# Another static order for the local attention stage of a transformer block, with one pass of the search moved to GpSimd

**Profiler page.** One profiled execution on the slowest core, in us unless ns is written; L12 is line 12 of the kernel. 1 busy time (PEld: TensorE's weight loads), 2 busy tenths in 40 slices (PEclk: granted clock), 3 DMA queues, 4 the chain that ended last, 5 costly groups with the idle time before them and its releaser, 6 DMA issues.

```text
span 513.5 us, 7872 instructions
## 1 busy us (share of the span) xinstructions
PE 394.1 (77%) x2266; PEld 254.9 (50%) x2270; DVE 310.9 (61%) x883; ACT 273.4 (53%) x492; POOL 114.9 (22%) x156
## 2 busy tenths in 40 slices
PE   0859899679687419768688989994976869999980
PEld 0637445344343307645446555553854555666660
DVE  3454487787877684758666766775466742343223
ACT  2125367756656734853457888874575214555530
POOL 5420101000000000000344554323000034666430
PEclk9999999898989855969987999999695988999995
DMA  9960000000000000010000111100001041122104
GB/s 180 331 187 0 2 0 1 0 0 0 0 0 1 0 0 2 0 43 1 22 26 25 33 37 36 28 17 21 1 0 41 1 102 32 43 61 63 32 26 128
DMA packets 21857, 19.55 MB, mean 38 GB/s; under 512 B 6124, under 2 KB 17124, under 8 KB 21828
## 3 DMA queue, kind: packets, MB, share of 16 engines
q1 hardware_dynamic: 17472, 12.41, 8.6%
q0 software_dynamic: 3216, 6.21, 5.0%
q10 hardware_dynamic: 1140, 0.57, 0.5%
HBM read 14.06 MB, written 5.11 MB: 37 GB/s over the span
## 4 chain that ended last, share of the span: by engine, by line
PE 35%; DVE 24%; issue 15%; ACT 11%; DVEq 2%; DMA 1%; ACTq 0%; POOL 0%; SPq 0%; POOLq 0%
PE pb L1145 27%; ACT early L484 5%; PE pb L1239 4%; DVE early L801 3%; PE pb L1416 2%; DVE early L789 2%; DVE el L1073 2%; DVE early L840 2%; DVE k L796 2%; DVE s_all L848 1%; DVE kmove L779 1%; ACT el L515 1%; DVE el L1043 1%; ACT silu L593 1%; DVE kneg L781 1%
## 5 line engine op out<-in xcount | busy, mean ns | idle before, releaser
L1145 PE MATMUL pb<-w,et 128*128 x184 | 93.2, 631 | 1.2 <-ACT et L585 1.2
L381 POOL DMA_INDIRECT et<-rows_scratch,rows_from x46 | 45.9, 998 | 203.7 <-DVE rows_to L1028 154.3
L484 ACT ACTIVATE early<-s_all,kneg 128x1024 bf16<-128x1024 f32 (+1 forms) x64 | 73.7, 1151 | 16.9 <-DVE kneg L781 16.6
L1145 PE MATMUL pb<-qk,qs 128*128 128x512 f32 x128 | 66.3, 647 | 17.9 <-ACT el L461 16.7
L1073 DVE TENSOR_TENSOR el<-silu,pb 128x512 f32<-128x512 f32 x46 | 31.4, 682 | 70.0 <-ACT silu L593 70.0
L1145 PEld LDWEIGHTS pb<-w,el 128*128 128x128 f32 x368 | 47.3, 195 | 41.5 <-issue 41.5
L1145 PE MATMUL pb<-w,el 128*128 x368 | 51.8, 285 | 13.8 <-ACT el L598 8.3
L388 POOL DMA_INDIRECT y_scratch<-et,rows_to x46 | 45.2, 982 | 54.2 <-DVE et L1081 48.1
L1239 PE MATMUL pb<-ident,el 128*128 128x128 f32 x256 | 39.9, 307 | 10.6 <-DVE el L905 10.3
L1145 PEld LDWEIGHTS pb<-w,et 128*128 128x128 f32 x184 | 32.8, 199 | 28.2 <-issue 26.9
L593 ACT ACTIVATE silu<-pb 128x512 f32<-128x512 f32 x46 | 27.4, 596 | 34.9 <-PE pb L1145 34.5
(11 more groups left out here) (233 smaller groups left out, 644.9 us busy)
## 6 DMA issues: line engine op xcount, KB each, us to landing
w<-in_L_ffn_w_e_dram SPq DMA_DIRECT2D x2, 2048.0 KB, 11.3
x_sb<-y_scratch SPq DMA_DIRECT2D x16, 128.0 KB, 2.5
x_sb<-in_L_attn_x_dram SPq DMA_DIRECT2D x2, 512.0 KB, 6.2
rows_scratch<-x_sb SPq DMA_DIRECT2D x4, 256.0 KB, 2.7
out_dram<-x SPq DMA_DIRECT2D x8, 128.0 KB, 1.9
et<-rows_scratch,rows_from POOLq DMA_INDIRECT x46, 2.9
y_scratch<-et,rows_to POOLq DMA_INDIRECT x46, 2.3
silu<-in_L_ffn_w_s_dram SPq DMA_DIRECT2D x2, 256.0 KB, 4.9
```

Source lines behind the costliest of these rows:

```text
L381: pool.indirect_dma_start(out=rows_in[:, n % 4, :], out_offset=None, in_=rows_d[b], in_offset=bass.IndirectOffsetOnAxis(ap=rows_from[:, b, ...
L484: act.activation(ajunk, s_all[:, t, :], ACT.Sign, bias=col(kneg, t * 4 + r), accum_out=col(kcount, t) if r == 3 else ksum[:]).then_inc(q[" ...
L1145: return pe.matmul(out, lhsT, rhs, start=start, stop=stop)
```

**Old kernel.**

- median of 3 runs: 511.46 us (510.93 to 515.92)
- time of the profiled execution: 515.24 us
- span of the profiled execution: 513.5 us
- TensorE matmul busy: 394.1 us (77%)
- VectorE busy: 310.9 us (61%)
- ScalarE busy: 273.4 us (53%)
- GpSimd busy: 114.9 us (22%)
- mean granted TensorE clock: 0.899 of full speed

**Task.**

```python
# x: 2 batches x 1024 rows x 128, float32
h = layernorm(x) * (1 + ca) + sa
q, k, v = split(h @ local_qkv_w)                    # head dim 32
local = softmax(q @ k.T * scale) @ v                # all keys
q, k, v = split(h @ sparse_qkv_w)
scores = q @ k.T * scale
kth = top_k(scores, 102)[..., -1:]                  # the 102nd largest of 1024
sparse = softmax(where(scores >= kth, scores, NEG_INF)) @ v
mem = memory_head(h)                                # softmax over 64 slots
pred = prediction_head(h)
x = x + ga * (concat(local, sparse, mem, pred) @ warboss_w + warboss_b)
h = layernorm(x) * (1 + cb) + sb
x = x + gb * (0.5 * shared_experts(h) + 0.5 * top2_of_8_experts(h))
```

**Modification.** The local stage has a new order on TensorE, VectorE, ScalarE and GpSimd, written out as eleven laps in place of the hardware loop: a lap now holds parts of up to four row tiles (i, i-1, i-2, i-3). Each batch has semaphores of its own, and each semaphore counts tiles. The guess is held positive (kguess) in place of negated (kneg), so Sign is taken of guess minus score. The last count of the first batch's tiles writes its signs to a buffer of two bf16 tiles (under), and GpSimd multiplies the scores with them; that product takes the place of VectorE's pass that kept the scores under the guess, for all but the last row tile of the first batch. For the second batch VectorE still makes that pass, without the small negation ahead of it. The negation of the sparse row maxima is done once for all tiles, the reciprocal of the local sums is moved away from its use, and the check of the thresholds also demands that the guess was positive, with one more small instruction. The Abs pass (spread) writes to a buffer of its own.

```diff
-        kneg = sb("kneg", [P, 4 * TT])
-        kguess = sb("kguess", [P, 1])
+        kguess = sb("kguess", [P, 4 * TT])
+        silu = sb("silu", [P, 3, GRP])
+        under = silu[:, 0:2, :].rearrange("p a c -> p (a c)").bitcast(BF16).rearrange("p (a c) -> p a c", a=2)
+        sjunk = early[:, 16 * P:18 * P].bitcast(BF16)
...
@@ -365,13 +365,37 @@
             pool.memset(qs[:], 0.0).then_inc(q["qs0"], 1)
             pool.wait_ge(q["qs0"], 1)
             pool.wait_ge(q["a_qk"], NT + 2)
-            with pool.Fori(0, NT) as i:
+            padded, kept = [0] * B, [0]
+
+            def padded_queries(i, b):
+
+                pool.wait_ge(q["k_y"], kept[0])
+                padded[b] += 1
+                if i > 0:
+                    pool.wait_ge(q[f"b_sl{b}"], i)
+                    pool.wait_ge(q[f"b_sc{b}"], i)
+                for head in range(2):
+                    last = pool.tensor_copy(qs[HD * (2 + head):HD * (3 + head), b, head, :],
+                                            qk[HD * head:HD * (head + 1), i + NT * b, :])
+                last.then_inc(q[f"b_qs{b}"], 1)
+
+            def keep(t):
+
                 for b in range(B):
-                    pool.wait_ge(q["b_sc"], i * 2 + (b + 1))
-                    for head in range(2):
-                        last = pool.tensor_copy(qs[HD * (2 + head):HD * (3 + head), b, head, :],
-                                                qk[HD * head:HD * (head + 1), i + NT * b, :])
-                    last.then_inc(q["b_qs"], 1)
+                    pool.wait_ge(q[f"b_qs{b}"], padded[b])
+                kept[0] += 1
+                pool.wait_ge(q["k_c3"], t + 1)
+                if t > 0:
+                    pool.wait_ge(q["k_m2"], t)
+                pool.tensor_tensor(kwork, s_all[:, t, :], under[:, t % 2, :], ALU.mult).then_inc(q["k_y"], 1)
+
+            for i in range(0, NT + 3):
+                if 0 <= i - 3 < NT - 1:
+                    keep(i - 3)
+                if 0 <= i - 1 < NT:
+                    padded_queries(i - 1, 1)
+                if i < NT:
+                    padded_queries(i, 0)
 
...
             def spread(t):
-
-                act.wait_ge(q["k_up"], t * 4 + 1)
-                act.wait_ge(q["k_cnt"], t * 4 + 1)
-                act.activation(ajunk[:, 0:S // 2], s_all[:, t, 0:S // 2], ACT.Abs, accum_out=kabs[:]).then_inc(q["k_abs"], 1)
+                if t < NT:
+                    act.wait_ge(q["b_se0"], t + 1)
+                    act.wait_ge(q["k_abs"], t)
+                else:
+                    act.wait_ge(q["k_cnt"], t * 3)
+                    act.wait_ge(q["k_c3"], t)
+                if t > 0:
+                    act.wait_ge(q["k_up"], t * 4 - 2)
+                act.activation(sjunk if t < NT else ajunk[:, 0:S // 2], s_all[:, t, 0:S // 2], ACT.Abs, accum_out=kabs[:]).then_inc(q["k_abs"], 1)
 
             def count(t, r):
 
                 act.wait_ge(q["k_up"], t * 4 + (r + 2))
-                act.activation(ajunk, s_all[:, t, :], ACT.Sign, bias=col(kneg, t * 4 + r),
-                               accum_out=col(kcount, t) if r == 3 else ksum[:]).then_inc(q["k_cnt"], 1)
-
-            local_exp(0, 0)
-            act.wait_ge(q["mem_s"], 1)
-            act.activation(om[:], om[:], ACT.Exp).then_inc(q["mem_e"], 1)
-            local_exp(0, 1)
-            turned_local(0, 0)
-            with act.Fori(1, NT) as i:
-                act.wait_ge(q["b_sn"], i * 2 - 1)
-                spread(i - 1)
-                local_exp(i, 0)
-                count(i - 1, 0)
-                turned_local(i - 1, 1)
-                local_sum_out(i - 1, 0)
-                count(i - 1, 1)
-                local_exp(i, 1)
-                count(i - 1, 2)
-                turned_local(i, 0)
-                local_sum_out(i - 1, 1)
-                count(i - 1, 3)
-            turned_local(NT - 1, 1)
-            local_sum_out(NT - 1, 0)
-            local_sum_out(NT - 1, 1)
-            act.wait_ge(q["b_sn"], TT)
-            spread(NT - 1)
-            for r in range(4):
-                count(NT - 1, r)
+                if r == 3 and t < NT:
+                    act.wait_ge(q["s_lo"], 1)
+                    if t >= 2:
+                        act.wait_ge(q["k_c3"], t - 1)
+                        act.wait_ge(q["k_y"], t - 1)
+                act.activation(under[:, t % 2, :] if r == 3 and t < NT else ajunk, s_all[:, t, :], ACT.Sign,
+                               scale=-1.0, bias=col(kguess, t * 4 + r),
+                               accum_out=col(kcount, t) if r == 3 else ksum[:]).then_inc(q["k_c3" if r == 3 else "k_cnt"], 1)
+
+            def memory_exp():
+                act.wait_ge(q["mem_s"], 1)
+                act.activation(om[:], om[:], ACT.Exp).then_inc(q["mem_e"], 1)
+
+            for i in range(1, NT + 2):
+                if 0 <= i - 1 < NT:
+                    local_exp(i - 1, 0)
+                if 0 <= i - 2 < NT:
+                    count(i - 2, 1)
+                if i == 1:
+                    memory_exp()
+                if 0 <= i - 2 < NT:
+                    turned_local(i - 2, 1)
+                if 0 <= i - 2 < NT:
+                    count(i - 2, 2)
+                if 0 <= i - 1 < NT:
+                    spread(i - 1)
+                if 0 <= i - 1 < NT:
+                    local_exp(i - 1, 1)
+                if 0 <= i - 2 < NT:
+                    local_sum_out(i - 2, 1)
+                if 0 <= i - 2 < NT:
+                    count(i - 2, 3)
+                if 0 <= i - 2 < NT:
+                    local_sum_out(i - 2, 0)
+                if 0 <= i - 1 < NT:
+                    count(i - 1, 0)
+                if 0 <= i - 1 < NT:
+                    turned_local(i - 1, 0)
+            act.wait_ge(q["b_sn"], 1)
 
             def sparse_exp(m, s):
                 act.wait_ge(q["t_tr"], m)
...
 
             def move(t, r):
-                dve.wait_ge(q["k_cnt"], t * 4 + (r + 2))
+                dve.wait_ge(q["k_cnt"], t * 3 + (r + 1))
                 dve.wait_ge(q["k_up"], t * 4 + (r + 2))
-                dve.tensor_scalar(kmove[:], ksum[:], float(S - 2 * AIM), kstep[:, 0:1], ALU.add, ALU.mult).then_inc(q["k_u"], 1)
+                dve.tensor_scalar(kmove[:], ksum[:], -float(S - 2 * AIM), kstep[:, 0:1], ALU.add, ALU.mult).then_inc(q["k_u"], 1)
                 dve.wait_ge(q["k_u"], t * 3 + (r + 1))
-                dve.scalar_tensor_tensor(col(kneg, t * 4 + (r + 1)), kmove[:], DAMP[r], col(kneg, t * 4 + r), ALU.mult,
+                dve.scalar_tensor_tensor(col(kguess, t * 4 + (r + 1)), kmove[:], DAMP[r], col(kguess, t * 4 + r), ALU.mult,
                                          ALU.add).then_inc(q["k_up"], 1)
 
             def keep(t):
 
                 dve.wait_ge(q["k_up"], t * 4 + 5)
-                dve.tensor_scalar(kguess[:], col(kneg, t * 4 + 3), -1.0, None, ALU.mult).then_inc(q["k_th"], 1)
-                dve.wait_ge(q["k_th"], t + 1)
-                dve.scalar_tensor_tensor(kwork, s_all[:, t, :], kguess[:, 0:1], s_all[:, t, :], ALU.is_lt,
+                dve.scalar_tensor_tensor(kwork, s_all[:, t, :], col(kguess, t * 4 + 3), s_all[:, t, :], ALU.is_lt,
                                          ALU.mult).then_inc(q["k_y"], 1)
 
 
@@ -801,7 +841,7 @@
                 dve.match_replace(kwork, k16[:, 0:8], kwork, NEG).then_inc(q["k_r"], 1)
...
+                dve.wait_ge(q["k_c3"], t + 1)
                 dve.wait_ge(q["k_m2"], t + 1)
                 dve.scalar_tensor_tensor(kpick[:], krank[:], col(kcount, t), k16[:], ALU.is_equal, ALU.mult,
...
@@ -809,8 +849,10 @@
             def full_search(b):
 
                 dve.wait_ge(q["thr_r"], NT * (b + 1) + 1)
-                dve.tensor_scalar(kpick[:, 0:NT], thr[:, NT * b:NT * (b + 1)], 0.0, None, ALU.is_gt, ALU.add,
-                                  accum_out=kfound[:]).then_inc(q["k_good"], 1)
+                step(dve.tensor_scalar(kpick[:, NT:2 * NT], kguess[:].rearrange("p (t r) -> p t r", r=4)[:, NT * b:NT * (b + 1), 3],
+                                       0.0, None, ALU.is_gt))
+                dve.scalar_tensor_tensor(kpick[:, 0:NT], thr[:, NT * b:NT * (b + 1)], 0.0, kpick[:, NT:2 * NT], ALU.is_gt,
+                                         ALU.mult, accum_out=kfound[:]).then_inc(q["k_good"], 1)
                 dve.wait_ge(q["k_sum"], b + 1)
                 dve.tensor_scalar(kflag[:], bank_of(7)[0:1, 511:512], -1.0, float(S), ALU.mult, ALU.add).then_inc(q["k_flag"], 1)
                 dve.wait_ge(q["k_flag"], b + 1)
...
                 dve.tensor_scalar(s_all[:, t, :].rearrange("p (a c) -> p a c", a=2), pb[1][:, :, :], SCALE, None,
-                                  ALU.mult, ALU.max, accum_out=col(smax, t)).then_inc(q["b_se"], 1)
-                dve.wait_ge(q["b_se"], n + 1)
-                dve.tensor_scalar(col(snmax, t), col(smax, t), -1.0, None, ALU.mult).then_inc(q["b_sn"], 1)
-
-            def tile(i, kept=True):
-
-                local_scores(i, 0)
-                guess(i - 1)
```

(139 more changed lines are left out.)

**Forecast.** The prediction took the local stage to be bound by the order of work between engines, with no engine full. Sum: 511.5 - 19 (six laps) - 1.5 (second batch's searches) = 491 us, 8 times in 10 within 484 to 499.

**Outcome.** Faster: a run takes 5.5% less time than it did.

The changed kernel took 484.82 us (484.09 to 486.19), the kernel before 513.69 us (510.93 to 515.94) beside it: a ratio of 0.9452, 95% interval 0.9421 to 0.9483. The profiled execution has a span of 483.2 us (513.5 before), and TensorE's mean granted clock was 0.911 (0.899 before). The forecast was 491 us within 484 to 499; the measured time lies 0.8 us above the lower bound.

What follows compares the result with a forecast made beforehand.

Steps and rivals of the forecast that it cites:

- That the stage was bound by its order, not by an engine: Local stage: no engine is full; the rest is order, one PSUM pair going round three engines twice a lap, 4.2 us each.
- The lap, forecast at 12.4 us: Steady lap of the local stage: all three engines fed, 12.4 us with semaphore hops, in place of 15.57.
- Six laps: Local stage, third lap to the eighth: 6 x 3.2 = 19 us removed, all on the path.
- The product on GpSimd hides: Local stage: GpSimd's product, estimated at 2.9 us, fits the roughly 5 us between one tile's second maximum and the next's first.
- the change takes the pass off VectorE, so a lap needs less: Local stage: keeping pass (1.28 us) and negations leave VectorE, which then needs about 10.9 us a lap.
- The end of the stage: Emptying the local stage's pipeline: old end 24 us, new three laps of about 11, 7 and 6 us; even within 3.
- Behind the stage: Second batch's searches: each loses one small VectorE instruction, 1 to 2 us in all; each search's check gains one.
- The clock: Local stage laps: TensorE will idle less, so its clock is expected to stay up; no size given.

**Why the forecast of 491 us was right in direction and its saving too small.**

**The main cause.** The local stage took 28.8 us less (131.5 to 102.7 us from the first score pass to the flag of the threshold check), about two thirds of it by its new order and one third by the hardware loops written out. A steady lap (one row tile of both batches) went from 15.6 to 11.80 us. Two kernels between the old and the new were measured. With the old order kept and only the hardware loops written out, a lap took 13.91 us, the stage 121.8 us and the kernel 501.2 us. With the new written-out order and the keeping pass (the one that keeps the scores under the guess) left on VectorE, a lap took 11.72 us, the stage 103.3 us (59.01 to 162.32) and the kernel 485.5 us. So of 28.8 us the written-out loops give 9.7, the order with its small savings (merged negations, no sign flip ahead of the pass) 18.5, and the move of the pass to GpSimd 0.6, less than the runs can tell apart. The parts are counted in this sequence, the loops written out first, from one profiled execution of each kernel; the order and the small savings were not measured apart.

**That the stage was bound by its order, not by an engine: right.** Before, VectorE was busy 12.47 us of 15.57, TensorE 11.51 and ScalarE 9.81; the exponent waited 3.04 and 2.64 us a lap for VectorE's score passes. With the old order written out VectorE was busy 12.11 us of 13.91; in the new order with the same passes on it, 11.16 of 11.72.

**The lap, forecast at 12.4 us and measured at 11.80.** This term was mis-sized. I took VectorE's need as 10.9 us and added 1.5 us for hops between engines. VectorE's own work was about 9.9 us (11.57 less the 1.66 by which the threshold pick was too long; 10.00 where the pick was moved away), it was idle only 0.23 us a lap, and in exchange stood the pick, which I had not seen. Some of the gaps in the trace of before belonged to the hardware loop: 0.92 us for four chained instructions there, 0.50 us in the same order written out. That writing out the loops would be worth anything was no term of my sum at all, and alone it gave a ratio of 0.9789. Six laps saved 22.4 us where I had 19.

**How the range held: partly luck.** Two misses went against each other. VectorE's need and the hops were put too high, and the held pick was not in the sum. Without the hold, with the pick moved behind the product, the kernel took 477.4 us, which lies below the range. The base was also 2.2 us low (511.5 us in the sum, 513.7 measured beside the change), so the saving was forecast at 20.5 us and measured at 28.9.

**The product on GpSimd hides: only half right.** It took 2.13 us (I had estimated 2.9) and no maximum waited for it. But the threshold pick (16 columns, the last step of a tile's search on VectorE) took 1.89 us in place of 0.23 while it ran. Thus 1.28 us of pass were taken off VectorE and 1.66 us of standing put on. The step "the change takes the pass off VectorE, so a lap needs less" failed: with the pass given back to VectorE the lap was 11.72 us. With the pick moved behind the product the standing went away, the lap fell to 10.68 us, of which TensorE was busy 10.51, and the kernel to 477.4 us.

The page "SBUF — State Buffer" of the Trainium skill (section "SBUF: two separate sides") says that VectorE and GpSimd share one pair of ports as an exclusive lock that whichever instruction starts first holds to its end, and that on VectorE it concerns instructions in a two-port mode and, against a GpSimd instruction that reads SBUF, those with two SBUF inputs. The trace agrees: the pick reads two SBUF tiles and waited until the product had ended, while the score pass out of PSUM ran beside a product in 1.23 us. An operation with one SBUF tile, the negation of the row maxima over 128x16, was held too: 1.69 us beside the last product, 0.17 us in the run without products. Which mode it ran in no trace shows. That a hold ends with GpSimd's product is shown; that the cause is the port is the page's account.

**The end of the stage, forecast as even within 3 us: wrong.** I set the 24 us from 168.5 us on against three emptying laps of 11, 7 and 6 us. Those emptying laps were sized well (11.80, 5.5 and 6.6 us by stretch). But the first of them was the eighth lap, which I had already counted among the six that get shorter, while most of the old eighth lap lay before 168.5 us. Counted from the end of the eighth lap, the old end was 16.4 us and the new one 12.2: 4.3 us saved. The first two laps gave 2.2 us more, also not in the sum.

**Behind the stage, forecast at 1 to 2 us: not shown.** From the flag to the end of the span it was 322.1 us before and 320.7 after. But the old order with its loops written out, which has the same work behind the stage as the kernel before, took 317.6 us there (granted clock 0.90 in place of 0.88). So a difference of 1.5 us between two executions shows nothing, and that it meets the forecast may be chance.

**The clock.** I expected TensorE's clock to stay up through the laps, and it was 1.00 in each steady lap. That is not what shortened the lap: a lap of before took 15.60 us at a granted clock of 0.89 and 15.57 at 1.00, so TensorE's speed did not set it. What a lower clock would cost the new lap, in which TensorE is busy 10.6 of 11.80 us at 1.00, no run shows.

**What to carry to other kernels.**

Fill the gaps between engines before shortening a pass: here the new order with its small savings gave 18.5 us, and a pass of 1.28 us taken off the busiest engine gave nothing, because the engine that took it over held that same engine up. When work goes from VectorE to GpSimd, look at what VectorE runs beside it, and put passes out of PSUM there rather than ones that read SBUF tiles (here both small ones were held, with two SBUF inputs and with one); moving the pick away from there took the kernel from 484.8 to 477.4 us here. In comparing a looped with a written-out kernel, count the loop as a cause by itself, and count each lap once when start, laps and end are added up.

**What the runs showed of the hardware.**

- A VectorE pass over 128x16 elements with two SBUF inputs took 1.89 us beside a GpSimd product of 2.13 us, and 0.23 us behind it. A VectorE pass out of PSUM over 128x1024 took 1.23 us beside it. GpSimd's product took 2.13 us in both cases.
- A negation over 128x16 elements from SBUF to SBUF took 1.69 us beside the product and 0.17 us without one. A one-column reciprocal and a one-column guess move took their usual 0.16 and 0.21 us beside it.
- Chained small VectorE instructions cost more in the hardware loop than written out: the second of a pair started 0.16 us after the first had ended, against 0.03 us. The four engines' loops written out shortened a lap from 15.6 to 13.91 us with the same instructions.
